# Linear attention's last chunk in front of the output projections

**Trace summary.** How to read it: one execution, slowest core, us unless ns; L and a number is a source line. 1 busy time by engine, 2 the same in 40 slices (tenths; PEclk the granted TensorE clock), 3 DMA queues, 4 the chain that set the end, 5 groups by cost and what they waited for, 6 DMA issues and landing times.

```text
span 1383.4 us, 19809 instructions
## 1 busy us (share of the span) xinstructions
PE 1348.6 (97%) x7388; PEld 900.1 (65%) x7388; DVE 887.4 (64%) x1367; ACT 701.8 (51%) x1279; POOL 806.4 (58%) x260
## 2 busy tenths in 40 slices
PE   9999999999989999999999999999999997889999
PEld 7678888888855555555555655555555543668787
DVE  5333333434368878788787878878787813568572
ACT  4222222222246667677666767766676785342420
POOL 4000000000019999999999999999999994352341
PEclk9999999999999999999999999999999998999999
DMA  6586666666557988988898889889888765430130
GB/s 232 160 263 189 209 195 203 198 200 202 167 161 173 224 194 197 205 203 200 195 216 187 203 198 210 202 194 218 189 201 191 172 142 127 146 122 2 33 120 31
DMA packets 112064, 244.61 MB, mean 177 GB/s; under 512 B 18757, under 2 KB 51825, under 8 KB 96622
## 3 DMA queue, kind: packets, MB, share of 16 engines
q1 hardware_dynamic: 100750, 161.72, 39.2%
q0 software_dynamic: 11232, 81.79, 29.4%
HBM read 101.34 MB, written 53.63 MB: 112 GB/s over the span
## 4 chain that ended last, share of the span: by engine, by line
PE 62%; DVE 3%; DMA 2%; ACT 1%; SPq 1%; issue 1%; POOL 0%; DVEq 0%; POOLq 0%
PE bank L767 18%; PE bank L780 16%; PE bank L752 16%; PE bank L1368 7%; PE bank L803 1%; PE bank L807 1%; PE bank L852 1%; DVE parts L898 1%; DVE o_part L1557 1%; DMA qs<-low 1%; PE bank L1235 1%; DMA dma_sum<-denominators 1%; DVE rec L1580 0%; SPq L667 0%; ACT keys L1403 0%
## 5 line engine op out<-in xcount | busy, mean ns | idle before, releaser
L982 POOL TENSOR_TENSOR pool_sum<-prob,pool_sum 128x2048 f32<-128x2048 f32 x141 | 675.3, 4790 | 400.5 <-PE bank L780 391.6
L898 DVE TENSOR_REDUCE parts<-bank 128x1 f32<-128x512 f32 x952 | 580.4, 681 | 131.6 <-PE bank L752 130.2
L1018 ACT ACTIVATE prob<-bank 128x512 f32<-128x512 f32 x896 | 455.1, 614 | 159.1 <-PE bank L767 159.1
L767 PE MATMUL bank<-qs,keys 97*128 97x512 f32 x1024 | 414.8, 412 | 4.2 <-PEq L89 2.4
L752 PE MATMUL bank<-keys,qs 96*128 96x512 f32 x952 | 378.8, 398 | 0.0
L767 PEld LDWEIGHTS bank<-qs,keys 97*128 97x128 f32 x1024 | 193.0, 189 | 156.4 <-issue 93.2
L780 PE MATMUL bank<-prob,vh 128*32 128x512 f32 x1792 | 214.0, 602 | 0.7 <-ACT prob L1018 0.7
L752 PEld LDWEIGHTS bank<-keys,qs 96*128 96x128 f32 x952 | 181.2, 190 | 38.9 <-issue 5.7
L248 ACT ACTIVATE khi<-bank,bk_sb 128x512 fp32r<-128x512 f32 x64 | 43.8, 690 | 216.3 <-PE bank L400 214.0
L315 DVE SCALAR_TENSOR_TENSOR klo<-bank,bk_sb,khi 128x512 fp32r<-128x512 f32 x64 | 47.7, 750 | 116.6 <-ACT khi L248 116.6
L780 PEld LDWEIGHTS bank<-prob,vh 128*32 128x32 f32 x1792 | 48.6, 109 | 107.6 <-issue 82.0
(11 more groups left out here) (210 smaller groups left out, 1254.7 us busy)
## 6 DMA issues: line engine op xcount, KB each, us to landing
dma_sum<-prob POOLq DMA_DIRECT2D x78, 1024.0 KB, 9.5
keys<-keys_high SPq DMA_DIRECT2D x112, 256.0 KB, 4.7
keys_high<-khi SPq DMA_DIRECT2D x16, 1024.0 KB, 4.4
keys_low<-klo SPq DMA_DIRECT2D x16, 1024.0 KB, 7.8
values<-o_part SPq DMA_DIRECT2D x16, 1024.0 KB, 8.8
vh<-values SPq DMA_DIRECT2D x32, 512.0 KB, 7.4
o_part<-in_ctxT SPq DMA_DIRECT2D x15, 1024.0 KB, 10.8
keys<-keys_low SPq DMA_DIRECT2D x56, 256.0 KB, 4.5
```

The costliest lines, as they stand in the source:

```text
L767: pe.matmul(score_bank(h, k)[:, :], keys[0:KM, u, k * P:(k + 1) * P], qs[0:KM, h % 3, :], start=True, stop=True).then_inc(score_ready, 1)
L898: dve.tensor_reduce(parts[:, n % C, n // C:n // C + 1], pass1[n % UNIT_BANKS][:, :], AX.X, ALU.max).then_inc(part_done, 1)
L982: pool.tensor_tensor(total, four(h, q), total, ALU.add).then_inc(pool_added, 1)
L1018: act.activation(one(h, k), score_bank(h, k)[:, :], ACT.Exp, scale=1.0 / math.sqrt(HD)).then_inc(exp_done, 1)
```

**Timings so far.**

| what | value |
|---|---|
| median of three runs | 1385.22 us (1383.62 to 1385.55) |
| profiled execution, its time and its span | 1385.13 us, 1383.4 us |
| TensorE busy | 1348.6 us, 97% of the span |
| 1247 to 1265.5 us: TensorE busy, granted clock | 17.08 of 18.50 us, 1.00 |
| 1265.5 to 1282 us | 15.32 of 16.50 us, 0.90 |
| 1282 to 1304.4 us | 20.89 of 22.40 us, 1.00 |
| 1304.4 to 1380.2 us | 75.79 of 75.80 us, 1.00 |
| fourth chunk's sums on TensorE | 1270.42 to 1274.37 us |
| fourth inverse on VectorE | 1275.02 to 1278.37 us |
| table load of ScalarE, then the first root of this norm | 1271.19 to 1272.47, 1272.48 to 1272.68 us |

**Reference program.**

```python
x = x + cross_attention(layernorm(x), ctx, ctx, ...)   # 16 heads of 32
x = x + linear_attention(layernorm(x), ...)
x = x + experts(layernorm(x), ...)

def linear_attention(x, ...):          # q, k = elu(.) + 1, causal
    s = s + k_i (x) v_i ;  z = z + k_i
    values_i = (q_i . s) / (q_i . z + 1e-06)
    return values @ Wo + bo
```

**Modification.** In TensorE's program the fourth chunk's sums come in front of the first projection. The projections of tiles 0, 1 and 2 go to banks 3, 2 and 1 (before: 3, 2 and 3), and that of tile 3, still in bank 6, moves from behind the second expert tile to in front of the second transpose. That transpose goes to bank 3 in place of 1. On ScalarE the fourth chunk's copies and its high part come in front of the first root, and on VectorE the fourth inverse in front of the first add. GpSimd's program stays as it is.

```diff
@@ TensorE
             causal_scores(3)
             sums(2)
-            pe.wait_ge(a_ready, 4 * C)
+            sums(3)
             linear_projection(0, 3)
-            sums(3)
             linear_projection(1, 2)
+            linear_projection(2, 1)
             transpose(0, 0, 1)
+            linear_projection(3, 6)
             pe.wait_ge(added, C + 1)
-            linear_projection(2, 3)
-            transpose(1, 1, 1)
+            transpose(1, 3, 1)
...
             expert_tile(0)
             expert_tile(1)
-            linear_projection(3, 6)
             pe.wait_ge(added, C + 2)
             transpose(2, 2, 1)
@@ ScalarE
             sums_out(2)
+            sums_out(3)
             high(2)
+            high(3)
             root(0, 1)
-            sums_out(3)
             root(1, 1)
             transposed(0, 0, 1)
-            high(3)
-            transposed(1, 1, 1)
+            transposed(1, 3, 1)
@@ VectorE
             invert(2)
+            invert(3)
             add(0, 3, 1)
             norm(0, 1)
-            invert(3)
             add(1, 2, 1)
             norm(1, 1)
             transposed_low(0, 0, 1)
-            transposed_low(1, 1, 1)
-            add(2, 3, 1)
+            transposed_low(1, 3, 1)
+            add(2, 1, 1)
             norm(2, 1)
```

**Effect.** About level: a run takes 0.25% more time than it did.

The changed kernel takes 1388.62 us (median of 21 runs, 1385.91 to 1392.16); the kernel before took 1385.23 us in the same sessions (21 runs, 1382.55 to 1387.28). The ratio is 1.0025 with a 95% interval of 1.0018 to 1.0032: slower by 3.4 us. The profiled execution after took 1387.18 us, with a span of 1385.5 us against 1383.4.

The account below looks back on a forecast made before the run. The prediction took TensorE as the path from the third chunk's sums to the experts, counting only its waits and clock. Terms -0.8 + 4.0 + 0 to 1.6 gave 3.2 to 4.8 us more: 1389.2 us, range 1383.8 to 1391.5.

Parts of the forecast that it names:

- Which of the two starts first: Behind the fourth inverse: GpSimd's low split of the next expert's weights starts about 0.3 us before the first xn.
- The prediction's way to a faster kernel: At the first norm: xn starts just ahead of GpSimd's split, leaving only the 0.8 us gain, 1384.4 us; no separate chance.
- How long xn is held: First xn under GpSimd's split: out 12.4 us after the fourth chunk's sums; TensorE, with 8.4 us of projections, idles about 4 us.
- The gain of the new order: Second transpose on TensorE: its 0.80 us wait goes because projections 2 and 3 stand in front, a 0.8 us gain.
- the slow clock behind the mask wait: TensorE after the 1.81 us mask wait: moved sums meet the slow clock that stretched a 3.01 us projection to 4.60; cancels.
- The clock behind the new wait: TensorE behind its roughly 4 us idle for the first xn: a slow clock may again lose up to 1.6 us.

**Why the prediction was right.**

The prediction was 1389.2 us, slower, because the first layernorm output (xn) would fall under GpSimd's split of the next expert's weights. The measured time is 1388.62 us, 3.4 us slower than before, and that is the cause. In the changed kernel the xn instruction takes 4.45 us in place of 0.55, and TensorE waits 4.19 us for it. Three variants were timed beside the kernel before, 1385.37 us there. With GpSimd held back until two xn are done, and the new order otherwise as it is, xn takes 0.55 us, the wait is 0.27 us, and the kernel takes 1382.80 us. With the old order and GpSimd's split moved forward so that it meets the first xn, the kernel takes 1389.15 us. The third variant, the new order with ScalarE's first root in front of the fourth chunk's high part, takes 1385.00 us.

Point by point:

- **Which of the two starts first.** The prediction read from the chain behind the third chunk's inverse that the split would start about 0.3 us ahead of xn, and called that margin thin. It was 0.34 us (1276.70 and 1277.04). What sets it is ScalarE's program: the high part of the fourth chunk, which releases GpSimd, stands in front of the table load and the root, which release VectorE. With the root in front of the high part, xn came first by 1.70 us; the split then met the second xn, 3.81 us long, TensorE waited 1.48 us for that one, and the kernel took 1385.00 us, within the noise of the kernel before. The prediction's way to a faster kernel, the first xn just ahead of the split and 1384.4 us, had left out that the second xn then meets it.
- **How long xn is held.** The prediction counted 12.4 us from the end of the fourth sums to xn's end, and a wait of about 4 us. The trace has 12.3 us (1269.18 to 1281.49) and 4.19 us. Of the five traces (before, after, and the three variants), an xn met the split in four (in the kernel before the third one, off the path), and each time it ended 0.27 to 0.29 us behind the split. With GpSimd held back none met it, and all took 0.55 us. The Trainium skill states, in "SBUF — State Buffer", section "SBUF: two separate sides", that VectorE and GpSimd share one pair of ports as an exclusive lock, held for a whole instruction by whichever starts first, when VectorE's instruction is in a 2-port mode, or has two SBUF inputs and GpSimd's reads SBUF, and that the loser blocks fully. The lengths above agree with that, though no trace shows in which mode xn runs. The kernel before agrees too: its timeline on VectorE has an add that reads a PSUM bank at 0.68 us and a layernorm statistic at 0.69 us under the same split (1282.69 to 1287.34) that made the third xn 2.28 us long:

```profile
1283.06 0.68 DVE L1505 TENSOR_TENSOR res<-bank,res 128x512 f32<-128x512 f32 x1
1283.77 0.69 DVE L1509 BATCH_NORM_STATS2 stats<-res 128x6 f32<-128x512 f32 x1
```

- **The gain of the new order.** The prediction put it at 0.8 us, the wait in front of the second transpose, and let the slow clock behind the mask wait (TensorE's 1.8 us in front of whatever follows the third chunk's sums) cancel. This term was mis-sized: without the collision, with GpSimd held back, the new order gained 2.6 us (1382.80 against 1385.37). In their two traces, from the end of the mask wait to the last matmul, it is 111.7 us against 114.3. The transposes' waits give 0.5 us of that (0.80 to 0.27), and some 0.5 us is spread over the work and not assigned. The largest part, about 1.6 us, is the clock: in the kernel before the projection behind the mask wait ran 4.60 us in place of 3.01, and in the new order the sums behind the same wait ran at full clock.
- **The clock behind the new wait.** The prediction allowed 0 to 1.6 us. By the chain of work that ended last (the profile's view of what the end waited for), the transpose and the projection behind the 4.19 us wait took 4.8 us (1.12 and 3.67), and 3.4 us (0.66 and 2.78) with GpSimd held back: 1.35 us. The projection in that view, after the change and then with GpSimd held back:

```profile
1282.66 3.67 PE bank L1235 x12
```

```profile
1279.98 2.78 PE bank L1236 x12
```

The forecast sum was -0.8 + 4.0 + 0 to 1.6, or 3.2 to 4.8 us. The traces before and after have -0.80 for the old wait, +4.19 for the new one, +1.35 for the clock behind it and -1.6 for the clock ahead of it: 3.1 us, against 2.7 us between the two traces from the end of the mask wait on (117.0 and 114.3) and 3.4 us between the medians. That the forecast of 1389.2 came so close is partly luck: in these traces the clock gain that it left out offsets the clock loss that it allowed for.

Nor do single traces carry the sum to tenths. The execution traced after the change is among the faster ones (1387.18 us at a mean granted clock of 0.988, where the 21 runs have a median of 1388.62 us and a mean clock of 0.9863), and the five traces reach the end of the mask wait, ahead of all that was changed on TensorE, at 1265.23 to 1267.47 us. Against the 0.9871 of 27 runs of the kernel before, 0.9863 would be about 1.1 us more lost to the clock, an estimate, where the two traces give a gain of about 0.25 us. So how the 3.4 us divide into wait and clock stays open by about 1 us.

The granted clock in those stretches, from the windows of the kernel before (the projection behind the mask wait):

```profile
1265.90:1270.40 4.50, 4.50 (x12) 3.16 (x12) 3.19 (x1) 0.00 (x0) 1.17 (x1) 0.62 0.00 0
```

and of the kernel after (the sums behind the same wait; the wait for xn; the work behind that):

```profile
1265.20:1269.20 4.00, 3.97 (x81) 3.80 (x82) 3.14 (x1) 0.00 (x0) 0.71 (x1) 1.00 0.02 4
...
1277.30:1281.50 4.20, 0.05 (x1) 0.00 (x0) 4.20 (x2) 0.00 (x0) 3.90 (x1) 0.95 0.00 0
1281.50:1286.20 4.70, 4.66 (x17) 3.87 (x18) 2.93 (x7) 0.69 (x2) 0.00 (x0) 0.68 0.61 223
```

The columns are the stretch and its length, busy time of TensorE, its weight loads, VectorE, ScalarE and GpSimd (instructions), the granted clock, the share of the DMA engines and GB/s. A mean of 0.62 or 0.68 is part of the stretch at 1.2 GHz and part at 2.4.

**What to carry to other kernels.**

When a change moves a VectorE instruction on the critical path, look at what GpSimd runs at its new place, also when GpSimd's program isn't touched: here one layernorm output lost 3.9 us to a background split that ended at 1281.21 us and wasn't needed before the expert tile at 1292.81 us. Such a loss stands in the trace as a long VectorE instruction that ends just behind a GpSimd one, not as idle time, so compare the longest and the median duration of one line. Where a background instruction of several microseconds on GpSimd stretches a short VectorE instruction that someone waits for, try to start it behind that one: a single added wait of GpSimd did that here and turned 3.4 us lost into 2.6 us won. Then look at what the delayed instruction meets in its turn: the third layernorm output started only 0.04 us behind the end of the delayed split.

**What was not expected of the hardware.**

A wait of nearly the same length left TensorE's clock at full speed in some traces and at the slow level in others. Behind the mask wait the clock was 0.62 over the next 4.5 us in the kernel before (1.81 us of wait), and 1.00 in the four other traces (1.80 to 1.89 us). One of these, the old order with GpSimd's split moved forward, runs the same projection there in 3.06 us in place of 4.60. A wait of 1.92 us in that same trace, in front of the first transpose, was followed by a projection of 4.59 us. So the slow spell isn't tied to the instruction that follows.

One trace for each kernel doesn't say how often each order meets such a spell, but the mean granted clocks of whole runs bear on it. With the new order and GpSimd held back all 12 runs have 0.988 or 0.989, 0.9883 in the mean. The 27 runs of the kernel before lie between 0.985 and 0.989, with a mean of 0.9871; the seven of them at 0.989 took 1383.4 us in the mean, the other twenty 1385.6. The difference of the means, 0.0012 of 1383 us, is 1.6 us, the size of one spell. That fits a clock gain within the new order's 2.6 us in the mean run too; but these means don't show where in the span it lies, and it wasn't tested by itself.
